# Weight folds in three fp32r products, bias as rows of the up table, down product in four matmuls

**Trace summary.** How to read it: one execution, slowest core, us unless ns; L and a number is a source line. 1 busy time by engine, 2 the same in 40 slices (tenths; PEclk the granted TensorE clock), 3 DMA queues, 4 the chain that set the end, 5 groups by cost and what they waited for, 6 DMA issues and landing times.

```text
span 91.1 us, 2192 instructions
## 1 busy us (share of the span) xinstructions
PE 85.8 (94%) x648; PEld 76.5 (84%) x648; DVE 68.9 (76%) x221; ACT 63.2 (69%) x183; POOL 46.4 (51%) x79
## 2 busy tenths in 40 slices
PE   4999989999999999989999999999999999999960
PEld 1377867999798899789999999999999699979740
DVE  4415395989899996999898898999898798044480
ACT  2213917826795858699899978979999477954920
POOL 7503970394789489960999975818307240000000
PEclk9999999999999999999999999999999999999999
DMA  1999999999999920000000000820030303301236
GB/s 27 315 308 370 364 346 349 357 373 361 347 349 348 343 81 4 0 7 0 4 0 7 0 0 4 173 61 0 11 115 0 115 0 122 115 0 43 72 132 213
DMA packets 12858, 13.29 MB, mean 146 GB/s; under 512 B 1096, under 2 KB 12400, under 8 KB 12784
## 3 DMA queue, kind: packets, MB, share of 16 engines
q1 hardware_dynamic: 12560, 12.91, 44.7%
q10 hardware_dynamic: 288, 0.26, 0.8%
HBM read 10.53 MB, written 2.10 MB: 139 GB/s over the span
## 4 chain that ended last, share of the span: by engine, by line
PE 87%; DVE 5%; issue 2%; ACT 2%; DVEq 0%
PE ps_y L863 23%; PE ps_t L863 15%; PE ps_v L863 13%; PE ps_o L863 10%; PE ps_s L863 9%; PE ps_h L863 9%; PE ps_z L979 3%; PE ps_s L943 3%; DVE xs L582 2%; PE ps_z L863 1%; DVE vs L582 1%; ACT t_f L363 1%; ACT xs L363 1%; ACT wvs L363 1%; DVE x_sb L678 1%
## 5 line engine op out<-in xcount | busy, mean ns | idle before, releaser
L250 POOL TENSOR_TENSOR cs<-cT_sb,cs 128x512 fp32r<-128x512 f32 x6 | 7.7, 1291 | 8.5 <-ACT cs L363 8.5
L586 DVE BATCH_NORM_STATS2 stats<-x_sb 128x6 f32<-128x256 f32 x30 | 11.1, 412 | 0.9 <-DMA x_sb<-in_x 0.8
L863 PE MATMUL ps_t<-xs,mc 128*128 128x256 f32 x84 | 11.2, 282 | 0.3 <-DVE xs L582 0.3
L863 PEld LDWEIGHTS ps_t<-xs,mc 128*128 128x128 f32 x84 | 10.4, 188 | 0.7 <-DVE xs L582 0.7
L863 PE MATMUL ps_v<-wvs,cs 128*128 128x256 f32 x72 | 9.8, 285 | 0.2 <-DVE vs L582 0.2
L863 PE MATMUL ps_y<-wbs,zs 128*128 128x256 f32 x72 | 9.4, 280 | 0.0
L863 PEld LDWEIGHTS ps_v<-wvs,cs 128*128 128x128 f32 x72 | 9.0, 189 | 0.4 <-issue 0.4
L863 PE MATMUL ps_o<-vs,pts 128*128 128x256 f32 x63 | 9.0, 288 | 0.0
L863 PEld LDWEIGHTS ps_y<-wbs,zs 128*128 128x128 f32 x72 | 8.8, 189 | 0.0
L250 POOL TENSOR_TENSOR xs<-xT_sb,xs 128x512 fp32r<-128x512 f32 x6 | 7.7, 1290 | 1.6 <-ACT xs L363 1.6
L863 PEld LDWEIGHTS ps_o<-vs,pts 128*128 128x128 f32 x63 | 8.1, 190 | 0.2
(11 more groups left out here) (155 smaller groups left out, 226.8 us busy)
## 6 DMA issues: line engine op xcount, KB each, us to landing
xT_sb<-in_xT SPq DMA_DIRECT2D x8, 256.0 KB, 6.9
cT_sb<-in_ctxT SPq DMA_DIRECT2D x8, 256.0 KB, 7.0
x_sb<-in_x SPq DMA_DIRECT2D x8, 256.0 KB, 7.0
cw_sb<-in_conv_wT SPq DMA_DIRECT2D x4, 512.0 KB, 6.1
out<-x_sb SPq DMA_DIRECT2D x7, 256.0 KB, 2.2
up_sb<-in_up_aug SPq DMA_DIRECT2D x2, 260.0 KB, 4.6
dw_sb<-in_down_w SPq DMA_DIRECT2D x1, 512.0 KB, 6.8
ua<-ua SPq DMA_DIRECT2D x1, 512.0 KB, 4.5
```

Source lines behind the costliest of these rows:

```text
L250: g.tensor_tensor(lo, src, raw(hi), ALU.subtract).then_inc(done, 1)
L586: v.bn_stats(stats[:, b % 2, t, :], src[:, b, t, :]).then_inc(st_ok, 1)
L863: return t.matmul(dst, lhsT, rhs, start=start, stop=stop, skip_group_check=True)
```

**Timings so far.**

| | kernel before |
|---|---|
| time, median of 3 runs | 92.33 us |
| profiled execution: its own time, its span | 92.92 us, 91.1 us |
| busy: PE (TensorE matmul) | 85.8 us (94%), 648 instructions |
| busy: PEld (its weight loads, beside the matmuls) | 76.5 us (84%) |
| busy: DVE (VectorE) | 68.9 us (76%) |
| busy: ACT (ScalarE) | 63.2 us (69%) |
| busy: POOL (GpSimd) | 46.4 us (51%) |

**Computes.**

```python
# x, ctx: (8, 256, 256); E = 8 experts, R = 64
n = layernorm(x)
q, k, v = n @ w_q, ctx @ w_k, ctx @ w_v
x = x + softmax(causal(q @ k.T / 16)) @ v

n = layernorm(x)
m1, m2 = n.mean(axis=1), (n * n).mean(axis=1)        # per batch, over its rows
iv = 1 / (sigma * sigma)
loss = (m2 @ iv.T - 2 * m1 @ (mu * iv).T + sum(mu * mu * iv)) / 256
idx = argmin(loss)                                   # one expert per batch
h = relu(n @ down_W[idx] + down_b[idx])              # 64 wide
a = h @ up_W[idx] + up_b[idx]
y = a @ conv_W[idx].T + conv_b[idx]
out = x + (n @ base_W.T + base_b) + y
```

**Change tried.** The up and conv weights are split like the others: ScalarE makes the high halves (`up_high`, `conv_high`), GpSimd the low ones (`up_low`, `conv_low`), into buffers that hold two experts. The fold multiplies the halves in three fp32r products in place of one fp32 product. conv_b + base_b is split too and goes by two DMAs into rows 66 and 67 of `ub`, beside rows of ones in `hb`, so that the expert product adds it, and VectorE's `fold_sum` is gone. The chosen down weights stand as high and low half side by side; the matrix product with z's low half and with its high half are four matmuls in place of six, and they leave the two parts of h in the two halves of the partitions. ScalarE adds the bias to one part (`h_low`), VectorE adds the parts (`h_sum`), and two relus and `h_lo` follow. The last batch keeps its down product. The order of the steps on all engines is changed with it. The diff, cut to its core:

```diff
-        row_bias = sb("row_bias", [P, E, D])
+        cws = [sb(f"cws{h}", [P, 2, KD, D], f32r) for h in (HI, LO)]
+        ups = sb("ups", [P, 2, 2, KD, R + 1], f32r)
         conv8 = sb("conv8", [E, D])
         base8 = sb("base8", [E, D])
         bias8 = sb("bias8", [E, D])
+        bias_hl = [sb(f"bias{h}", [E, D], f32r) for h in (HI, LO)]
...
-        u_f = sb("u_f", [P, 2, 2, D])
...
-        dsel = sb("dsel", [P, 2, 2, KD, 2, R], f32r)
-        h_f = sb("h_f", [P, HD, S])
+        dsel = sb("dsel", [P, 2, KD, 2, R], f32r)
+        h_b = sb("h_b", [R, 2, S])
+        h_f = sb("h_f", [R, 2, S])
+        h_last = sb("h_last", [P, S])
...
-            sp.wait_ge(q["bias8_ok"], 1)
-            sp.dma_start(row_bias[R:R + 1, :, :], bias8[:, :]).then_inc(q["bias_ok"], 16)
...
+            sp.wait_ge(q["bias_hi"], 1)
+            sp.wait_ge(q["bias_lo"], 1)
+            for h in (HI, LO):
+                sp.dma_start(raw(ub[R + 2 + h:R + 3 + h, :, :]), raw(bias_hl[h][:, :])).then_inc(q["bias_ok"], 16)
...
+            def up_low(j):
+                pool.wait_ge(q["up_hi_ok"], j + 1)
+                sub_lo(ups[:, LO, :, :, :], up_sb[:, 2 * j:2 * j + 2, :, :], ups[:, HI, :, :, :], q["up_lo_ok"])
+
+            def conv_low(e):
+                pool.wait_ge(q["cw_hi_ok"], e // 2 + 1)
+                sub_lo(cws[LO][:, e % 2, :, :], cw_sb[:, e, :, :], cws[HI][:, e % 2, :, :], q["cw_lo_ok"])
+
+            def bias_low():
+                pool.wait_ge(q["bias_hi"], 1)
+                sub_lo(bias_hl[LO][:, :], bias8[:, :], bias_hl[HI][:, :], q["bias_lo"])
+
...
+            up_low(0)
+            x_lo(2)
             c_lo(2)
             rstd1(1)
-            x_lo(2)
+            conv_low(0)
             rstd1(2)
+            conv_low(1)
             rstd2(0)
...
-                    src = raw(dws[:, bass.ds(e, 1), :, :, :]).rearrange("p e h k (a r) -> p (e h k) a r", a=1)
-                    dst = dsel[:, b % 2, :, :, :, :].rearrange("p h k a r -> p (h k) a r")
-                    a.activation(dst, src.broadcast_to((P, 2 * KD, 2, R)), ACT.Copy).then_inc(q["dsel_ok"], 1)
+                    src = raw(dws[:, bass.ds(e, 1), :, :, :]).rearrange("p e h k r -> p (e h) k r")
+                    dst = dsel[:, b % 2, :, :, :].rearrange("p k h r -> p h k r")
+                    a.activation(dst, src, ACT.Copy).then_inc(q["dsel_ok"], 1)
...
-            def relu(b, e):
+            def h_low(b, e):
 
                 act.wait_ge(q["h_ready"], b + 1)
+                if b >= 2:
+                    act.wait_ge(q["h_sum"], b - 1)
+                a.activation(h_b[:, b % 2, :], h_ps[b][R:2 * R, :], ACT.Identity,
+                             bias=bd_sb[R:2 * R, bass.ds(e, 1)]).then_inc(q["h_bias"], 1)
+
+            def relu(b):
+
+                act.wait_ge(q["h_sum"], b + 1)
                 if b >= HD:
-                    act.wait_ge(q["h_lo"], b - HD + 1)
                     act.wait_ge(q["y_ready"], b - HD + 1)
-                bias = bd_sb[:, bass.ds(e, 1)]
-                a.activation(ha[:, b % HD, :], h_ps[b], ACT.Relu, bias=bias).then_inc(q["h_hi"], 1)
-                a.activation(h_f[R:2 * R, b % HD, :], h_ps[b][R:2 * R, :], ACT.Relu,
+                a.activation(ha[0:R, b % HD, :], h_f[:, b % 2, :], ACT.Relu).then_inc(q["h_hi"], 1)
+                a.activation(hb[0:R, b % HD, :], h_f[:, b % 2, :], ACT.Relu).then_inc(q["hb_ok"], 1)
...
+            def up_high(j):
+                act.wait_ge(up_in[j // 2], 16)
+                if j >= 1:
+                    act.wait_ge(q["u_ready"], j)
+                copy_hi(ups[:, HI, :, :, :], up_sb[:, 2 * j:2 * j + 2, :, :], q["up_hi_ok"])
+
+            def conv_high(j):
+                act.wait_ge(conv_in[j], 16)
+                if j >= 1:
+                    act.wait_ge(q["u_ready"], j)
+                copy_hi(cws[HI][:, :, :, :], cw_sb[:, 2 * j:2 * j + 2, :, :], q["cw_hi_ok"])
+
             def u_hi(j):
-                act.wait_ge(q["u_sum"], j + 1)
-                copy_hi(ua[0:R + 1, 2 * j:2 * j + 2, :], u_f[0:R + 1, j % 2, :, :], q["u_hi"])
+                act.wait_ge(q["u_ready"], j + 1)
+                bank = fold_bank[j][0:R + 1, :].rearrange("p (e d) -> p e d", e=2)
+                copy_hi(ua[0:R + 1, 2 * j:2 * j + 2, :], bank, q["u_hi"])
...
+            up_high(0)
+            pt_hi(0)
+            conv_high(0)
+            x_hi(2)
             t_hi(1)
-            pt_hi(0)
             c_hi(2)
-            x_hi(2)
             v_hi(1)
-            split_base_weights()
             exps(1)
-            v_hi(2)
+            t_hi(2)
             pt_hi(1)
...
+            def h_sum(b):
+
+                dve.wait_ge(q["h_bias"], b + 1)
+                if b >= 2:
+                    dve.wait_ge(q["hb_ok"], b - 1)
+                    dve.wait_ge(q["h_lo"], b - 1)
+                v.tensor_tensor(h_f[:, b % 2, :], h_ps[b][0:R, :], h_b[:, b % 2, :], ALU.add).then_inc(q["h_sum"], 1)
+
             def h_lo(b):
 
-                dve.wait_ge(q["relu_ok"], b + 1)
                 dve.wait_ge(q["h_hi"], b + 1)
-                sub_lo(ha[R:2 * R, b % HD, :], h_f[R:2 * R, b % HD, :], ha[R:2 * R, b % HD, :], q["h_lo"])
+                if b >= HD:
+                    dve.wait_ge(q["y_ready"], b - HD + 1)
+                v.scalar_tensor_tensor(out=ha[R:2 * R, b % HD, :], in0=h_f[:, b % 2, :], scalar=0.0,
+                                       in1=raw(ha[0:R, b % HD, :]), op0=ALU.max, op1=ALU.subtract).then_inc(q["h_lo"], 1)
...
-            def fold_sum(j):
-
-                dve.wait_ge(q["u_ready"], j + 1)
-                if j == 0:
-                    dve.wait_ge(q["bias0"], 1)
-                    dve.wait_ge(q["bias_ok"], 16)
-                if j >= 2:
-                    dve.wait_ge(q["u_lo"], j - 1)
-                bank = fold_bank[j][0:R + 1, :].rearrange("p (e d) -> p e d", e=2)
-                v.tensor_tensor(u_f[0:R + 1, j % 2, :, :], bank, row_bias[0:R + 1, 2 * j:2 * j + 2, :], ALU.add).then_inc(q["u_sum"], 1)
-
             def fold_lo(j):
                 dve.wait_ge(q["u_hi"], j + 1)
-                sub_lo(ub[0:R + 1, 2 * j:2 * j + 2, :], u_f[0:R + 1, j % 2, :, :], ua[0:R + 1, 2 * j:2 * j + 2, :], q["u_lo"])
+                bank = fold_bank[j][0:R + 1, :].rearrange("p (e d) -> p e d", e=2)
+                sub_lo(ub[0:R + 1, 2 * j:2 * j + 2, :], bank, ua[0:R + 1, 2 * j:2 * j + 2, :], q["u_lo"])
...
-            t_lo(1)
             discriminator()
             pt_lo(0)
+            t_lo(1)
             moments1(1)
-            v_lo(1)
+            moments1(2)
             residual(0)
             row_max(1)
-            moments1(2)
             moments2(0)
+            t_lo(2)
+            pt_lo(1)
+            v_lo(1)
...
                     else:
-                        last = mm_split(h_ps[b], [dsel[:, b % 2, h, k, :, :].rearrange("p a r -> p (a r)") for h in (HI, LO)],
-                                        [zs[:, b % DEEP, h, k, :] for h in (HI, LO)], k == 0, k == KD - 1)
+                        weights = dsel[:, b % 2, k, :, :].rearrange("p h r -> p (h r)")
+                        for h in (LO, HI):
+                            last = mm(h_ps[b], weights, zs[:, b % DEEP, h, k, :], k == 0 and h == LO, k == KD - 1 and h == HI)
...
-            def fold(j, parts=(0, 1)):
-
-                pe.wait_ge(up_in[j // 2], 16)
-                pe.wait_ge(conv_in[j], 16)
+            def fold(j):
+
+                pe.wait_ge(q["up_lo_ok"], j + 1)
                 if j == 2:
                     pe.wait_ge(q["v_lo"], 2)
                 if j == 3:
-                    pe.wait_ge(q["u_sum"], 2)
-                bank = fold_bank[j]
-                for s in parts:
+                    pe.wait_ge(q["u_lo"], 2)
+                for s in range(2):
+                    e = 2 * j + s
+                    pe.wait_ge(q["cw_lo_ok"], e + 1)
                     for k in range(KD):
-                        last = mm(bank[0:R + 1, s * D:(s + 1) * D], up_sb[:, 2 * j + s, k, :], cw_sb[:, 2 * j + s, k, :],
-                                  k == 0, k == KD - 1)
-                if s == 1:
-                    last.then_inc(q["u_ready"], 1)
+                        last = mm_split(fold_bank[j][0:R + 1, s * D:(s + 1) * D], [ups[:, h, s, k, :] for h in (HI, LO)],
+                                        [cws[h][:, s, k, :] for h in (HI, LO)], k == 0, k == KD - 1)
+                last.then_inc(q["u_ready"], 1)
...
             project_t(1)
-            fold(0)
             transpose_p(0)
             project_v(1)
-            loss_constant()
             attend(0)
             scores(1)
+            project_t(2)
             project_v(2)
-            project_t(2)
+            loss_constant()
             transpose_p(1)
+            fold(0)
+            scores(2)
+            attend(1)
+            project_t(3)
+            transpose_p(2)
+            transpose_z(0)
+            project_v(3)
+            attend(2)
+            scores(3)
+            project_t(4)
```

(282 more changed lines are left out.)

29 lines of the change are left out of this document (20 added, 9 removed).

**After the run.** New time over old: 1.0277, so slower.

The changed kernel takes 95.12 us, the median of four runs (94.81 to 95.62), against 92.46 us for the kernel before: a ratio of 1.0277, with a 95% interval of 1.0228 to 1.0326. It is slower by 2.7 us.

The account below looks back on a forecast made before the run. The prediction took TensorE to bound the kernel: 2.8 us saved on folds and down products, less 1.8 us of early idle time, gives 1.0 us, from 92.33 to 91.3 us, range 89.4 to 93.6.

Parts of the forecast that it names:

- The savings on TensorE: TensorE's folds and down products: 1.2 us less for four folds, 1.7 us less for seven batches, together 2.8 us.
- the price, 1.8 us: Early TensorE idle time: 0.9 us before the first attention product plus 0.9 us at the moved fold, taken off the savings.
- the move of the first fold: First fold, formerly filling TensorE during the first softmax, now behind the second batch's transposes: 0.9 us idle at two places.
- The first wait of 0.9 us: TensorE idle before the first attention product, where the first fold had filled the first softmax: 0.9 us.
- The second one, at the moved fold: TensorE idle near the second batch's transposes, the fold needing both conv halves split, queued on GpSimd: 0.9 us.
- about 13 us more for GpSimd: GpSimd's added subtractions: eight conv tiles at 1.29 us each and four up tiles, about 13 us.
- The other side: ScalarE and VectorE, full mid-kernel, fall behind by the added 4 us; TensorE waits each batch: 94.5 us; slower by over 2%: 0.23.

**Why the prediction was wrong.**

**The outcome and its main cause.** The change takes some 2.5 to 3.0 us of work off TensorE (a fold takes 1.40 instead of 1.73 us four times by the chain of waits, a down product 0.47 instead of 0.71 us seven times), and the kernel became 2.7 us slower, because TensorE waits some 5 to 6 us more, most of it between 12.5 and 60 us. The larger part of these waits came with the new order of the lists and the longer way of h. With the split of the weights left out (folds in fp32 from the loaded weights) and these two kept, the kernel took 94.02 and 94.96 us, and 95.47 us with the first fold in its old place besides. That is 1.3 to 3.0 us above the kernel before, with 1.7 us less of down products: 3.0 to 4.7 us of added waits without any split. The split adds the rest, some 1 to 2.4 us, and GpSimd's part of it is isolated: with its low halves of the up and conv weights left out, the changed kernel took 93.81 instead of 95.12 us, 1.3 us less (1.6 by the ratios to the kernel before).

**The savings on TensorE** were forecast at 2.8 us and came as 3.0 by the chain of waits, about 2.5 by the starts of the matmuls. This part was right.

**The step that failed is the price, 1.8 us, all of it early.** The prediction priced only the move of the first fold, at 0.9 us twice, and what the change cost was some 5 to 6 us. The first wait of 0.9 us came as forecast, 1.01 us before the first attention product. The second one, at the moved fold, didn't come: 0.28 us before the transposes, and none at the fold. The rest came later, with pieces at 38, 46 and 56 us. Nor is the early wait a price that can be paid back: with it taken away by moving one VectorE step, the kernel took 95.93 us (94.79 to 96.03), and the second softmax's transposes waited 1.15 us instead of 0.28. With the first fold put back where it was (and folds in fp32), the wait moved on to the next batch's scores, 1.26 us, and the kernel took 95.47 us. Put at nothing were the queue of GpSimd, the longer way of h and the new order of the other steps.

**GpSimd's queue.** The prediction wrote down about 13 us more for GpSimd, from the right rows, and then asked only ScalarE and VectorE whether they had room. GpSimd was busy for 30 us of the 40 from 20 to 60 us, and with some 12 of the 13 us in that stretch that makes 42 us of work for 40 us. So the queue there had to fall behind. The traces show it: GpSimd was 96% busy from 20 to 60 us, from 60 to 70 us it still had 7.90 us of work where it had 4.31 before, and TensorE waited 1.11 us for the normalised rows of one batch, which stood behind 2.56 us of conv weights. Its price is the 1.3 to 1.6 us given above. Eight such subtractions without any use, added to the kernel before, cost 4.1 us, but there VectorE's low halves of the fold table took 5.5 instead of 2.6 us beside them, which doesn't happen in the changed kernel.

**The longer way of h** is a cost only in the old order. In the kernel before, with nothing else changed, it cost 3.3 us (95.79 us), since VectorE's sum stood behind steps of other batches and the next down product had to wait for it, 1.91 us at the second one. In the changed kernel, putting the old way back cost 4.2 to 4.4 us (99.56 us).

**The new order of all the other steps** is priced by no run for itself. The new order with the old work took 102.96 us. Of that, 3.3 us arose in one early stall; without it the time would still be some 7 us above the kernel before, with the same matmuls. So the new order and the new way of h belong together, and neither can be priced in the other's order.

**The other side** named in the prediction, a time of 94.5 us because ScalarE and VectorE, full in the middle, fall behind by 4 us, came near the measured 95.12 us, but not by its mechanism. From 20 to 60 us VectorE was busy for 33.5 us where it had been for 36.7, ScalarE for 32.7 instead of 32.8; the engine that filled up was GpSimd, which it passed over. That the number is near is in part luck.

**What stays open.** With GpSimd's low halves left out the kernel was still 1.1 us above the kernel before, with 2.5 to 3.0 us less of TensorE's work. About 4 us of waits are thus left. ScalarE's 5.9 us of high halves can have some 1 us of them at most, the difference between the whole split and its low halves; the kernel that left them out took 95.12 us once and 98.17 to 99.37 us with an early stall and a lower clock. The rest lies in the new order and the way of h. That it is the chain of each batch's softmax over GpSimd, VectorE and ScalarE is what the two moved gaps speak for; which step of it sets the pace isn't shown.

**What to carry to other kernels.**

When work moves to another engine, add it to that engine's busy time in the stretch where it lands, for every engine that gets some, before pricing single waits. Here the sum gave 42 us for 40, and that alone said that the queue would fall behind, though it was worth only 1.3 to 1.6 us of the loss. A new order of the lists is a term of its own and needs a price: here it was the larger one. Filling one gap of TensorE can just show the next one, as it did here twice; ask which chain would let the next step come earlier. And a list of steps tuned for one division of the work prices a new division wrongly, so a part of such a change tried alone can lose what it wins in the whole.

**What the runs showed of the hardware.**

VectorE waited for GpSimd on small operations too. Operations of VectorE on 128x16 elements in SBUF took 0.17 us alone and 1.20 and 1.24 us beside a 128x512 subtraction of GpSimd, each ending within 0.03 us of that subtraction; a scaled maximum of 128x2 elements took 0.66 instead of 0.16 us in the same way. A 128x512 subtraction of VectorE with both inputs in SBUF took 1.69 us beside one of GpSimd and 0.68 us with GpSimd idle. With one input in PSUM, the memory that matmuls write, it wasn't so: in the changed kernel the subtraction of 65x512 elements that makes the low half of the fold table took 0.69 us although it began, at 52.3 us, in the middle of a 128x512 subtraction of GpSimd (51.46 to 52.75 us). With both inputs in SBUF, in the kernel before with the eight idle subtractions on GpSimd, two such steps took 3.23 us instead of 1.28.

The Trainium skill, SBUF — State Buffer, section SBUF: two separate sides, says that the port pair shared by the two engines is an exclusive lock held for a whole instruction by whichever starts first. These rows agree, the end times above all.

The granted clock followed one wait. After TensorE had stood still for 2.74 us, early in the run of the new order with the old work, the next 2 us ran at 0.50 and the 2 us after at 0.70 of full speed; attention's nine matmuls took 2.00 us instead of 1.34. In the changed kernel, with a longest wait of 1.1 us, the clock stayed at 1.00, and so it did around a wait of 1.91 us in the kernel before with the new way of h. The long wait was there where GpSimd's subtraction began before VectorE's six small operations were through (16.4 us), and not where it began after them (17.05 us in the changed kernel).
